# A new inverse stage, and the statistics of seven units put off, in a kernel of four pre-activation layers

## The diff under test

It has two parts.

The inverse stage is written anew. `X3` holds a whole sample, in four groups of eight channels, so runs are 1792 B; each group of the next sample is asked for when VectorE has finished that group of this one. The modes are laid out by halves of the channels: the even channel of a pair on partitions 0 to 63, the odd one on 64 to 127. For this the mixing matrices' columns are permuted on the host (`in_pairs`), `Di` stands twice, once on each partition half, the modes come in runs of 32 elements, 128 B, by four DMAs instead of two, and the second mode mixing negates runs of 16 columns (`groups=2`). The two matmuls of a pair use the two halves of the array's rows, and write two banks; ScalarE reads both. A sample is stored in eight DMAs instead of two (`STORES`).

In the fractal stage the statistics of units 2 to 8 are not taken in iterations 4 to 10 but in the iterations that `LATE` names, from `X` behind `x_back` and no longer from `X1`.

```diff
+            LATE = {2: 11, 3: 11, 4: 12, 5: 13, 6: 13, 7: 14, 8: 15}
+            def stats_of_x1(s, u, j, late=False):
                 cg, t = divmod(u, T)
+                g = 2 * cg + j
+                if late:
+                    if j == 0:
+                        after(dve, sem["x_back"], U(s, u) + 1)
+                    dve.bn_stats(s1.rows[:, t, g, :], X[:, s.par, t, :, 2 * g:2 * g + 2])
+                    return
...
                         if u > 1 and cur and level <= 2:
-                            stats_of_x1(cur, u - 2, level - 1)
+                            if u - 2 not in LATE:
+                                stats_of_x1(cur, u - 2, level - 1)
+                            for v in LATE:
+                                if LATE[v] == u:
+                                    stats_of_x1(cur, v, level - 1, late=True)
...
-                    neg = Rb[64 * h + 32:64 * h + 64, par, :, 0:32]
+                    neg = Rb[64 * h + 32:64 * h + 64, par].rearrange("p m (k v) -> p m k v", k=groups)
+                    neg = neg[:, :, :, 0:C // groups]
...
-        X3 = z.sb("X3", [R, 4, T, NP, CG, NY])
+        X3 = z.sb("X3", [R, NLG, T, NP, LG, NY])
...
             def load_modes(e, par):
                 for h in range(2):
-                    sp.dma_start(UT[:, par, :, h, :], d["y3"][e, h].rearrange("(a b) v -> b a v", b=64))\
-                      .then_inc(ys_in[par], 16)
+                    for k in range(2):
+                        sp.dma_start(UT[64 * k:64 * k + 64, par, :, h, :],
+                                     d["y3"][e, h].rearrange("(a b) v -> b a v", b=64)[:, :, 32 * k:32 * k + 32])\
+                          .then_inc(ys_in[par], 16)
 
             def sample(e, par, more):
-                for cg in range(NCG):
-                    sp.wait_ge(sem["f_done"], e * 16 + (2 * cg + 2))
-                    if cg == 0 and more:
-                        load_modes(e + 1, 1 - par)
-                    if cg < 4:
-                        load(e, cg + 4)
-                    elif more:
-                        load(e + 1, cg - 4)
+                for lg in range(NLG):
+                    sp.wait_ge(sem["f_done"], e * 16 + (4 * lg + 4))
+                    if more:
+                        if lg == 0:
+                            load_modes(e + 1, 1 - par)
+                        load(e + 1, lg)
...
-                    last = pe.matmul(PS[:, 2 + cp % 2, k * W:k * W + W],
-                                     UT[:, par].rearrange("b a h (q c) -> b (a h q) c", c=C)[:, :, 2 * cp + k], Di[:],
-                                     start=True, stop=True)
+                    half = slice(64 * k, 64 * k + 64)
+                    last = pe.matmul(PS[:, 2 * (cp % 2) + k, 0:W],
+                                     UT[half, par].rearrange("b a h (q c) -> b (a h q) c", c=C // 2)[:, :, cp],
+                                     Di[half, :], start=True, stop=True)
...
-                    act.activation(V[:, cp % 4, :], PS[:, 2 + cp % 2, 0:2 * W], ACT.Copy).then_inc(sem["vev_done"], 1)
+                    act.activation(V[:, cp % 4], PS[:, 2 * (cp % 2):2 * (cp % 2) + 2, 0:W], ACT.Copy).then_inc(sem["vev_done"], 1)
...
-                        pool.dma_start(d["out"][i * 2 + par, t * R:t * R + R], OUT[:, par, t]).then_inc(out_[par], 16)
+                        for y0 in range(0, W, W // STORES):
+                            pool.dma_start(d["out"][i * 2 + par, t * R:t * R + R, y0:y0 + W // STORES, :],
+                                           OUT[:, par, t, y0:y0 + W // STORES, :]).then_inc(out_[par], 16)
```

More of the change, by code:

```diff
@@ L678, in _, with mix_modes @@
             looped(dve, body, steps, per_turn=keep.steps_a)
-def mix_modes(nc, name, B, pairs, d, spec, out, R, acol, bcol):
+def mix_modes(nc, name, B, pairs, d, spec, out, R, acol, bcol, groups=1):
     SC = 128
@@ L1363, in pass_inverse @@
     R = H // 2
+    LG = 8
+    NLG = C // LG
+    STORES = 4
     with Scope(nc, "e_") as z:
-        X3 = z.sb("X3", [R, 4, T, NP, CG, NY])
+        X3 = z.sb("X3", [R, NLG, T, NP, LG, NY])
         OUT = z.sb("OUT", [R, 2, T, W, C])
-        UT = z.sb("UT", [64, 2, 32, 2, 64])
-        V = z.sb("V", [P, 4, 2 * W])
-        Di = z.sb("Di", [64, W])
+        UT = z.sb("UT", [P, 2, 32, 2, 32])
+        V = z.sb("V", [P, 4, 2, W])
+        Di = z.sb("Di", [P, W])
         Gr = z.sb("G", [P, T, R])
@@ L1373, in pass_inverse @@
         sem = {n: z.sem(n) for n in names}
-        xin = [z.sem(f"xin{k}") for k in range(4)]
+        xin = [z.sem(f"xin{k}") for k in range(NLG)]
         out_ = (sem["out0"], sem["out1"])
@@ L1403, in _ @@
             load_modes(0, 0)
-            for cg in range(4):
-                load(0, cg)
+            for lg in range(NLG):
+                load(0, lg)
             with sp.Fori(0, B // 2 - 1) as i:
@@ L1425, in over_rows @@
                 for t in range(T):
-                    last = pe.matmul(PS[0:R, 4 + 2 * (cp % 2) + t, 0:2 * W], Gr[:, t, :], V[:, cp % 4, :],
+                    last = pe.matmul(PS[0:R, 4 + 2 * (cp % 2) + t, 0:2 * W], Gr[:, t, :],
+                                     V[:, cp % 4].rearrange("p k y -> p (k y)"),
                                      start=True, stop=True)
@@ L1462, in pair @@
                     e16 = i * 32 + 16 * par
-                    after(dve, out_[par], i * 32)
+                    after(dve, out_[par], i * (32 * STORES))
                     for cp in range(16):
-                        cg, k = divmod(cp, 2)
+                        lg, k = divmod(cp, LG // 2)
                         if k == 0:
-                            dve.wait_ge(xin[cg % 4], i * 128 + (64 * par + 32 * (cg // 4) + 32))
+                            dve.wait_ge(xin[lg], i * 64 + (32 * par + 32))
                         dve.wait_ge(sem["f_ready"], e16 + (cp + 1))
@@ L1531, in tables @@
     t["Di3"] = t["Di3"][:, by_phase]
+    t["Di3"] = np.concatenate([t["Di3"]] * 2, 0)
     t["F3"] = t["F3all"]
@@ L1549, in mixing, with in_pairs @@
     return np.ascontiguousarray(out.reshape(P, n // 2 * m, 2 * C))
+def in_pairs(table):
+    p, m, v = table.shape
+    return np.ascontiguousarray(table.reshape(p, m, 2, C // 2, 2).transpose(0, 1, 4, 2, 3).reshape(p, m, v))
 class Keep:
@@ L1581 @@
     arrays["R1"] = mixing(L1_conv_R_real, L1_conv_R_imag)
-    arrays["R3"] = mixing(L3_conv_R_real, L3_conv_R_imag)
+    arrays["R3"] = in_pairs(mixing(L3_conv_R_real, L3_conv_R_imag))
     wt = np.ascontiguousarray(np.asarray(L1_conv_W).T)
```

17 lines of the change are left out of this document (8 added, 9 removed).

## What the kernel has to compute

```python
x = x + _L0_conv_ref(_gn(x), ...)  # fractal: box sums at 4 scales, slope of their logs
x = x + _L1_conv_ref(_gn(x), ...)  # spectral: 32 x 32 modes mixed, plus a linear map, relu
x = x + _L2_conv_ref(_gn(x), ...)  # 7 x 7 depthwise Gaussian, relu, times 2.25
x = x + _L3_conv_ref(_gn(x), ...)  # spectral: 64 x 64 modes mixed, no relu
```

```python
xd = jsp_fft.dct(xt, type=2, axis=-1, norm='ortho')
xf = jnp.fft.rfft(xd, axis=-2, norm='ortho')
y = jnp.einsum('ijab,ejab->eiab', R, xf[..., :64, :64])
yr = jnp.fft.irfft(jnp.pad(y, ...), n=nX, axis=-2, norm='ortho')
yd = jsp_fft.idct(yr, type=2, axis=-1, norm='ortho')
```

## Where the time went without the edit

| what | value |
|---|---|
| median of 3 runs | 8670.28 us (8654.77 to 8682.28) |
| the profiled execution | 8672.36 us |
| its span | 8670.7 us |
| granted TensorE clock, mean | 0.886 |
| TensorE, matmul busy | 7411.1 us, 85% |
| VectorE busy | 5662.7 us, 65% |
| ScalarE busy | 3838.0 us, 44% |
| DMA | 1175.15 MB in 780,387 packets, mean 136 GB/s |

### One profiled run, no edit

One profiled execution on the slowest core, in us unless ns is written; L12 is line 12 of the kernel. 1 busy time (PEld: TensorE's weight loads), 2 busy tenths in 40 slices (PEclk: granted clock), 3 DMA queues, 4 the chain that ended last, 5 costly groups with the idle time before them and its releaser, 6 DMA issues. The chain is left out here.

```text
span 8670.7 us, 105831 instructions
## 1 busy us (share of the span) xinstructions
PE 7411.1 (85%) x34656; PEld 4564.0 (53%) x34656; DVE 5662.7 (65%) x10505; ACT 3838.0 (44%) x5030; POOL 276.3 (3%) x146
## 2 busy tenths in 40 slices
PE   5888888888888886599999997999999998439887
PEld 2454455444545454366666663666666666435444
DVE  8989999898999986245444445555555554465444
ACT  4666677677777765123323332343343343101111
POOL 0000000000000000100000000000000000000000
PEclk9888898999999887688888888999999999669998
DMA  1111111111112214544444437676676675689998
GB/s 73 65 65 66 65 66 65 66 65 66 66 65 79 78 69 130 100 136 156 135 133 134 137 131 199 165 178 173 162 181 168 166 178 136 226 276 253 258 254 238
DMA packets 780387, 1175.15 MB, mean 136 GB/s; under 512 B 154850, under 2 KB 693842, under 8 KB 759618
## 3 DMA queue, kind: packets, MB, share of 16 engines
q1 hardware_dynamic: 641858, 920.90, 35.8%
q10 hardware_dynamic: 133120, 140.54, 6.2%
q0 software_dynamic: 5120, 110.11, 4.0%
HBM read 706.47 MB, written 464.91 MB: 135 GB/s over the span
## 5 line engine op out<-in xcount | busy, mean ns | idle before, releaser
L432 PE MATMUL a_PS<-a_H,a_band 128*128 128x448 f32 x5120 | 2230.0, 594 | 397.6 <-DVE a_H L537 319.4
L432 PEld LDWEIGHTS a_PS<-a_H,a_band 128*128 128x128 f32 x5120 | 1046.0, 210 | 1422.9 <-issue 1217.7
L1165 PE MATMUL d_PS<-d_N,d_Bd 128*128 128x504 f32 x3072 | 1375.2, 600 | 84.2 <-ACT d_R L1272 59.5
L361 ACT ACTIVATE a_L<-a_PS,a_eps 128x896 f32<-128x896 f32 x1024 | 1024.4, 1000 | 594.9 <-PE a_PS L432 594.0
L1028 DVE SCALAR_TENSOR_TENSOR c_XO<-c_PS,c_XC 128x128 f32<-128x128 f32 x1792 | 495.8, 397 | 765.8 <-PE c_PS L950 762.1
L1165 PEld LDWEIGHTS d_PS<-d_N,d_Bd 128*128 128x128 f32 x3072 | 577.0, 193 | 738.9 <-issue 733.7
L1348 DVE TENSOR_TENSOR d_X<-d_R,d_X 128x504 f32<-128x504 f32 x512 | 347.8, 679 | 877.2 <-ACT d_R L1272 872.9
L370 ACT ACTIVATE a_X<-a_L,a_alp 128x224 f32<-128x224 f32 x1024 | 816.2, 797 | 6.7 <-DVE a_L L546 6.7
L1471 DVE TENSOR_TENSOR e_OUT<-e_PS,e_X 112x224 f32<-112x224 f32 x1024 | 425.6, 532 | 455.0 <-PE e_PS L1426 254.4
L984 ACT ACTIVATE c_XT<-c_PS 128x512 f32<-128x512 f32 x448 | 267.5, 597 | 1006.6 <-PE c_PS L939 1006.5
L1272 ACT ACTIVATE d_R<-d_PS,d_b 128x504 f32<-128x504 f32 x512 | 346.7, 680 | 779.1 <-PE d_PS L1165 667.7
(11 more groups left out here) (183 smaller groups left out, 8373.7 us busy)
## 6 DMA issues: line engine op xcount, KB each, us to landing
d_X<-tmp_x SPq DMA_DIRECT2D x512, 252.0 KB, 5.0
a_X<-in_x SPq DMA_DIRECT2D x32, 3584.0 KB, 19.1
c_XC<-tmp_x SPq DMA_DIRECT2D x448, 256.0 KB, 2.8
tmp_x<-d_X SPq DMA_DIRECT2D x512, 204.8 KB
tmp_x<-a_X SPq DMA_DIRECT2D x32, 3136.0 KB, 17.9
tmp_x<-c_XO SPq DMA_DIRECT2D x32, 3136.0 KB, 19.7
d_XR<-tmp_x ACTq DMA_DIRECT2D x256, 392.0 KB, 5.6
e_X<-tmp_x SPq DMA_DIRECT2D x256, 392.0 KB, 7.3
```

Source lines behind the costliest of these rows:

```text
L361: act.activation(out, PS[:, b0:b0 + 2, 0:2 * W], ACT.Ln, bias=eps[:, 0:1]).then_inc(sem["ln_done"], 1)
L432: last = pe.matmul(PS[:, 2 * (j % 2) + k, 0:2 * W], band[:, pos, :], Hb[:, u % 2, level, y1:y1 + HALF, :].rearrange("p y c -> p (y c)"), s ...
L1165: last = pe.matmul(PS[:, c % 2, 0:NW], Bd[:, c * 3 + s, :], N2[:, c % 4, :, s:s + NY], start=(s == 0), stop=(s == 2))
```

## Timing with the edit

The edit saved 1.8% of the run time.

The changed kernel takes 8518.71 us, median of four runs (8506.38 to 8520.44), against 8674.67 us for the kernel before; the ratio is 0.9821, 95% interval 0.9801 to 0.9840, so 156 us less. The forecast was 8568 us. Most of the gain is in the inverse stage, as forecast, and more of it than forecast; the fractal stage grew, as forecast, by more than forecast.

What follows compares the result with a forecast made beforehand. The prediction had TensorE and x3 loads bounding the inverse stage by turns, VectorE then TensorE the fractal stage. From 8672 us it took 122 us off for the inverse stage and added 18 us for the statistics: 8568 us, range 8500 to 8650 us.

Steps and rivals of the forecast that it cites:

- Which limit ends last: Inverse stage: loads end last at 45.7 us a sample, TensorE 4 us behind; 46 us taken, -122 us in all.
- the signs: Profile after: mode requests 46 us apart, no x3 wait above 1 us, TensorE's pair at 2.6 us, iterations 11 to 13 longer.
- The stop of 8 us: Inverse stage: VectorE's 8.27 us idle, put down to x3 loads behind the modes' request, goes with a whole sample's place.
- rival 3: Inverse stage: modes come late behind a store ending within 20 us, at least 54 us a sample, 8744 us; chance 0.05.
- The load term, 45.7 us: Inverse stage, per sample: store 18.5, x3 19.8 and modes 7.4 us added up; ends 41.2 and 50.5 us.
- the modes' term: Inverse stage loads: 1.05 MB of modes in 128 B runs at 142 GB/s, 7.4 us a sample.
- TensorE's term, 41.8 us: Inverse stage: the two partition halves hide one column pass of four, 0.24 us a pair, from 45.6 us a sample.
- The negation at no cost: Second mode mixing: negating runs of 16 instead of 32 elements costs nothing; were it doubled, 73 us.
- VectorE's own path, +0.3 us a sample: Fractal stage: removed statistics gain 5.0 us in iterations 5 to 10, ten added in 11 to 13 cost 5.3 us.
- TensorE's wait, +0.9 us: Fractal stage, iteration 13: TensorE waits longer for the extremes; half of 1.8 us a sample, bounds 0 and 1.8 us.
- the price of a sample that pays, 1.8 us: Fractal stage: two units take 27.31 us after a 2.20 us wait, 25.52 us after 1.13 us; half the samples already pay.
- rival 2: Inverse stage: TensorE becomes the bound as x3 comes near 419 GB/s, 41.8 us a sample, 8498 us; chance 0.15.

Runs made afterwards that it cites:

- short_runs: The changed kernel with x3 in eight groups of four channels, runs of 896 B, place for a whole sample kept: 8540.49 us.
- one_store: The changed kernel with a sample's output stored by two DMAs, as before the change, instead of eight: 8573.70 us.
- half_ring: The changed kernel with x3 in the old ring of half a sample, runs of 896 B, modes asked for ahead of the freeing load: 8660.23 us.
- one_half: The changed kernel with the odd channel's modes on partitions 0 to 63 too, so both matmuls of a pair use the same rows: 8579.16 us.
- inverse_only: The changed kernel with LATE empty, so the new inverse stage alone: 8495.00 us, ratio 0.9794 to the kernel before.
- late_only: The kernel before with only the put-off statistics (LATE) added, old inverse stage: 8703.18 us, ratio 1.0037 to the kernel before.
- late_in_waits: The changed kernel with the statistics of units 3 to 5 put off to iteration 14 and 6 to 8 to 15: 8433.62 us.
- later_and_15: The changed kernel with TensorE's transpose amid iteration 14's box sums and only units 5 to 8 put off, all to iteration 15: 8415.72 us.

## Looking back

### Why the forecast was right, and where it was not

**Which limit ends last: right.** Loads, with TensorE 4 us behind. short_runs and one_store change the transfers alone, and the sample grows while TensorE's shortest sample stays at 38.8 us. Of the signs, two failed: the requests for modes are 42.3 us apart instead of 46, and VectorE still has 18 waits for x3 behind the first, up to 7.6 us, where none above 1 us was to be left. That sign did not fit the forecast itself: where loads end last, something waits for them.

**The stop of 8 us goes: right, but the reason was half of it.** The prediction puts the stop down to loads that stand behind the modes. The 8.27 us it names are the wait beside the store, which one_store brings back with the place kept (7.7 us a sample); the modes' place in the queue made the second wait, of 5.70 us, which half_ring brings back alone, at 12.9 us. A store in two DMAs took 26 us to land, not the 20 us of rival 3. What the forecast did not see is that the parts of the new stage need each other: without the place TensorE's faster pair runs into a longer wait, without the pair the place ends at 45.6 us.

**The load term, 45.7 us, was mis-sized: 42.4 us.** It had three parts. The length of the runs was credited with 24.6 - 19.8 = 4.8 us a sample; short_runs shows 1.6. The store in eight pieces was costed at nothing ("has a sample's time"); one_store shows 3.4 us. And the sum added store, x3 and modes, each at the rate of a stretch of before, as if one followed the other; the stretch with the store moved 347 GB/s there and moves 419 GB/s in pieces. With two stores a sample takes 45.8 us, nearly the forecast's number; as the credit for the runs was 3.2 us too large, that is partly luck. No run measures the modes' term by itself. The prediction's 142 GB/s for 128 B beside 144 GB/s for 256 B are of stretches with a DMA share of 0.87 and 0.74; per busy time the shorter runs were 1.19 times as dear, so the trace is nearer to the prediction's estimate of 1.27 than it says.

**TensorE's term, 41.8 us, was mis-sized: 38.8 us.** One weight load, 0.24 us of a pair, was taken as hidden; 0.44 of 1.16 us were. The Trainium skill, "TensorEngine Tiling (Array Packing)", section "Key Properties", says that different tiles can load weights and multiply in parallel; the trace agrees, and one_half, which puts both on one tile of rows, takes the 0.44 us away.

**The negation at no cost: right.** The row is 2287 ns, as before, on runs of 16:

```profile
L755 DVE TENSOR_SCALAR b_R<-b_R x40: 2282/2287/2292, 3460.2 to 7786.4; 32x4096 f32<-32x4096 f32 x40
```

**VectorE's own path, +0.3 us a sample: right.** 129.7 to 130.0 us, in inverse_only against late_only 129.6 to 130.1. The row by which a removal gives 0.42 us and an addition costs 0.53 held, and held again in late_in_waits and later_and_15. Its signs came true: in the traces' means iterations 6 to 10 are 0.8 us shorter and 11 to 13 longer by 2.1, 1.1 and 2.1 us.

**TensorE's wait, +0.9 us: half of what it was.** From 13 to 15 the old order takes 26.6 and 27.5 us in two profiles, the new one 28.4 to 29.0 in six. The step that failed is the price of a sample that pays, 1.8 us, taken from the old wait of 2.20 us. The share of half was about right: in the two profiles of the old order 12 of 30 samples took 27.3 to 30.5 us, the others 25.5 us on average. But the wait grew to 4 to 5 us, beyond either row, and the low clock behind it reached into the box sums of iteration 14: in the changed kernel all samples but the last take 27.3 us or more, 29.0 us on average, 3.5 us over those that did not pay. The prediction had what it needed: its six late statistics at 0.53 us are 3.2 us on top of the 1 to 2 us of before. The part cost 24 to 34 us where 18 were forecast (ends -16 and 32).

**The sum: in part luck.** The inverse stage gave 175 us by inverse_only where 122 were forecast, and the statistics took 24 to 34 us where 18 were; the second miss hides some of the first in the 49 us by which the whole was off. The 42.4 us lie outside the 44 to 48 us that had the chance of 0.55, so the range held by its share of rival 2.

**The rivals.** The measured time is nearest to rival 2, TensorE as the bound, at 8498 us (with the +18 us of the other sums, 8501); it is a mixture: in 38.78 us samples TensorE is the bound, in the others the loads. The modes did not come late: after the stage's start TensorE waited for e_UT once in the changed kernel's trace, 0.7 us.

### What to carry to other kernels

Work that is put off must go where its engine waits, and the iterations that look short need not be those: VectorE had no wait in 11 to 13, and six instructions put there held up a short step of TensorE's on which a whole unit and its clock hung. Before one moves work out of the way of a wait, one should ask whether the waiting step can move: the transpose in another place was worth 69 us, the statistics in better places 85 us, and the two together 103 us. In a stage in which two limits lie within 10% a change to the one shows little before the other is lifted: the faster pair, even with the store in pieces, brought 2.5 of the 11.5 us a sample while the ring was left at half a sample. And a wait should be put down to what was in the queue when its load was issued: the longest wait before the change was for a load that stood ahead of the modes, not behind them.

### What the runs showed of the hardware

With DMA engines busy throughout, one sample's mix of a store of 6.4 MB and loads of 7.5 MB moved 299 GB/s with the store in two DMAs and 324 GB/s with it in eight; halving the runs of the loads from 1792 to 896 B took 10 GB/s, where in the rows of before runs of 896 B and 32 KB were 261 and 419 GB/s.

Two matmuls on different halves of the array's rows, one behind the other, hid 0.44 of 1.16 us of four passes of 224 columns.

After a wait of 3.97 us at the transpose, sixteen matmuls took 3.23 us that take 1.70 us, at a granted clock of 0.51; with TensorE kept busy through the same stretch it was 1.00, and they took 1.79 us.

A load of 0.4 MB issued in the same microsecond as a store of 6.4 MB landed after 26.2 us where the store was two DMAs, and after 10.4 us where it was eight.
